# Expert stage of a routed feed-forward block: unrolled slots, alternating half tiles, and the next weight offset read beside the weight copy

**Profile.** One profiled execution on the slowest core, in us unless ns is written; L12 is line 12 of the kernel. 1 busy time (PEld: TensorE's weight loads), 2 busy tenths in 40 slices (PEclk: granted clock), 3 DMA queues, 4 the chain that ended last, 5 costly groups with the idle time before them and its releaser, 6 DMA issues.

```text
span 356.6 us, 8659 instructions
## 1 busy us (share of the span) xinstructions
PE 326.3 (91%) x2578; PEld 300.3 (84%) x2578; DVE 279.2 (78%) x1115; ACT 223.1 (63%) x477; POOL 193.2 (54%) x224
## 2 busy tenths in 40 slices
PE   2799999999999999999988998897899999999980
PEld 2388788889888988899868898887799999999980
DVE  5378898898889888988979877778777777777750
ACT  2488987798779877987685676633334445344320
POOL 5016457644664567445723555764557656557651
PEclk9999999999999999999999999999999999999996
DMA  3383124347662657943429324499546555443300
GB/s 112 95 279 107 32 68 132 121 109 102 140 128 101 107 139 226 206 120 128 120 61 318 137 91 130 137 325 301 145 148 177 148 164 167 135 150 98 94 18 1
DMA packets 34487, 49.20 MB, mean 138 GB/s; under 512 B 4320, under 2 KB 26115, under 8 KB 34448
## 3 DMA queue, kind: packets, MB, share of 16 engines
q1 hardware_dynamic: 27504, 31.74, 35.8%
q0 software_dynamic: 6368, 16.92, 12.8%
q10 hardware_dynamic: 576, 0.07, 0.1%
HBM read 28.21 MB, written 20.96 MB: 138 GB/s over the span
## 4 chain that ended last, share of the span: by engine, by line
PE 66%; DVE 14%; issue 6%; ACT 5%; DMA 3%; DVEq 2%; SPq 1%; POOLq 0%; POOL 0%; ACTq 0%
PE mixed L638 13%; PE mixed L535 12%; PE flipped L522 6%; PE side L489 3%; PE scores L512 3%; PE scores L510 3%; PE scores L511 3%; PE side L555 3%; PE side L479 2%; PE flipped L621 2%; PE scores L621 2%; PE side L547 2%; PE flipped L622 2%; PE scores L622 2%; PE flipped L620 2%
## 5 line engine op out<-in xcount | busy, mean ns | idle before, releaser
L1414 POOL DMA_INDIRECT sorted_rows<-payload,slots x64 | 63.3, 989 | 79.4 <-DVE slots L1059 64.5
L1442 POOL DMA_INDIRECT out_dram<-y_out,tokens x71 | 75.4, 1061 | 46.7 <-DVE y_out L1112 30.0
L638 PE MATMUL mixed<-down_slot,hidden 128*128 128x128 f32 x568 | 70.2, 276 | 2.7 <-ACT hidden L819 2.5
L638 PEld LDWEIGHTS mixed<-down_slot,hidden 128*128 128x128 f32 x568 | 66.5, 192 | 3.2 <-ACT hidden L819 2.9
L535 PE MATMUL mixed<-v_sb,probs_t 128*128 128x128 f32 x512 | 69.0, 278 | 0.0
L760 ACT ACTIVATE probs<-scores,row_max 128x512 f32<-128x512 f32 x64 | 44.0, 687 | 35.0 <-DVE row_max L952 33.6
L535 PEld LDWEIGHTS mixed<-v_sb,probs_t 128*128 128x128 f32 x512 | 62.2, 192 | 0.2
L952 DVE TENSOR_REDUCE row_max<-scores 128x1 f32<-128x512 f32 x64 | 44.1, 688 | 18.3 <-PE scores L512 18.2
L803 ACT ACTIVATE f_hi<-side 128x256 fp32r<-128x256 f32 (+1 forms) x39 | 14.3, 365 | 50.7 <-PE side L598 50.7
L1080 DVE CAST up_slot<-w_parts 128x1024 fp32r x39 | 27.2, 697 | 21.8 <-issue 15.6
L522 PE MATMUL flipped<-ident,probs 128*128 128x128 f32 x256 | 39.0, 275 | 0.4 <-ACT probs L760 0.3
(11 more groups left out here) (189 smaller groups left out, 765.0 us busy)
## 6 DMA issues: line engine op xcount, KB each, us to landing
rows<-sorted_rows SPq DMA_DIRECT2D x32, 388.0 KB, 3.4
x_tile<-in_L_attn_inputs_dram SPq DMA_DIRECT2D x16, 256.0 KB, 3.1
payload<-stored_gates SPq DMA_DIRECT2D x16, 256.0 KB, 9.3
sorted_rows<-pad_rows SPq DMA_DIRECT2D x9, 388.0 KB
w_parts<-in_L_ffn_W_dram SPq DMA_DIRECT2D x1, 2048.0 KB, 10.3
rows<-sorted_rows SPq DMA_DIRECT2D x7, 194.0 KB, 2.4
out_dram<-y_out,tokens POOLq DMA_INDIRECT x71, 2.7
gate<-stored_gates SPq DMA_DIRECT2D x16, 64.0 KB, 5.6
```

The costliest lines, as they stand in the source:

```text
L638: last = nc.tensor.matmul(mixed[k % 2][:, u * H:(u + 1) * H], hidden[:, k % 2, f, u * P:(u + 1) * P], down_slot[:, k % 3, f, :], start=(f ...
L1414: nc.gpsimd.indirect_dma_start(rows_dram, bass.IndirectOffsetOnAxis(ap=slots[:, c:c + 1], axis=0), payload[:, b.q, j, :], None).then_inc(s ...
L1442: nc.gpsimd.indirect_dma_start(out_rows, bass.IndirectOffsetOnAxis(ap=tokens[:, k % RING, u:u + 1], axis=0), y_out[:, k % RING, u, :], Non ...
```

**Old kernel.**

- time, median of 3: 359.42 us (358.67 to 359.94)
- time of the profiled execution: 358.41 us
- its span in the profile: 356.6 us
- TensorE busy: 91%
- VectorE busy: 78%
- ScalarE busy: 63%
- GpSimd busy: 54%
- down matmul (L638), 568 of them: 276 ns each, overlapped
- weight copy into up_slot (L1080), 39: 697 ns each
- gate multiply (L1105), 71: 340 ns each
- output scatter (L1442), 71: 1061 ns each on GpSimd
- chain that ended last: TensorE 66%, VectorE 14%, issue 6%, ScalarE 5%, DMA 3%

**Computes.**

```python
h = _layernorm(x) * (1 + ca) + sa
x = x + ga * attention(h)                 # Q = K = V = h @ Wq + bq
h = _layernorm(x) * (1 + cb) + sb
route = sigmoid(h @ Wr + br)              # 8 experts
for e in range(8):
    mask = (argmax(route) == e)
    out = out + mask * (gelu(h @ W1[e], approximate=False) @ W2[e])
x = x + gb * out * max(route)
```

**Change tried.** Every engine's expert-stage slots are written out with tile numbers known when the program is built; the hardware loops and the register arithmetic that went with them are gone. The seven half tiles are no longer tiles 32 to 38 but tiles 26, 28, ... 38, and the full ones 27, 29, ... 37 lie between them. On VectorE the offset of tile t+1 is read after the copies of tile t have been issued, and no longer at the head of tile t+1's own copies; tiles 12 and 26 are excepted, since their plans may not be ready, and read their offset in place. The wait for the plan moves to the copy of tile 12.

```diff
-        FFN_FROM, FFN_TO = EARLY // RING, (FULL - 2) // RING
-        def ffn_slots(eng, slot, first):
-            for k in range(first, RING * FFN_FROM):
-                slot(0, k)
-            with eng.Fori(FFN_FROM, FFN_TO) as i:
-                for k in range(RING):
-                    slot(i, k)
-            for k in range(RING * FFN_TO, TILES + 1):
-                slot(0, k)
+        def ffn_slots(slot, first):
+            for k in range(first, TILES + 1):
+                slot(k)
+        HALF_TILES = range(TILES - 2 * HALVES + 1, TILES, 2)
         def parts(t):
-            return 2 if not isinstance(t, int) or t < FULL else 1
+            return 1 if t in HALF_TILES else 2
+        def halves_till(t):
+            return sum(n < t for n in HALF_TILES)
...
-            with sp.Fori(EARLY // RING, FULL // RING) as i:
-                for k in range(RING):
-                    load(i, k)
...
+            for t in range(EARLY, TILES):
+                if t == HALF_TILES[0]:
+                    sp.wait_ge(half_plan_ready, 1)
+                load(t)
...
-                w = dve.value_load(mine, min_val=0, max_val=(E - 1) * F)
+                if t == EARLY:
+                    dve.wait_ge(plan_ready, 1)
+                if t == HALF_TILES[0]:
+                    dve.wait_ge(half_plan_ready, 1)
+                load_offset(t)
+                w = offsets[t]
                 wait(dve, up_done, 2 * (t - 1))
                 nc.vector.tensor_copy(up_slot[...], w1_parts[... bass.ds(w * 2, 2 * F)]).then_inc(up_filled, 1)
                 wait(dve, down_done, t - 2)
                 nc.vector.tensor_copy(down_slot[...], w2_sb[:, bass.ds(w, F)]).then_inc(down_filled, 1)
+                if t + 1 not in (EARLY, HALF_TILES[0]):
+                    load_offset(t + 1)
...
-                wait_apart(pool, y_ready, t + 1)
+                wait(pool, y_ready, t + 1)
```

More of the change, by code:

```diff
@@ L296, in wait @@
         def wait(eng, s, value):
-            if not isinstance(value, int) or value > 0:
+            if value > 0:
                 eng.wait_ge(s, value)
[L301 to L307, removed]
         def real(b):
@@ L314, in attention_slots @@
                 slot(k)
-        FFN_FROM, FFN_TO = EARLY // RING, (FULL - 2) // RING
-        def ffn_slots(eng, slot, first):
-            for k in range(first, RING * FFN_FROM):
-                slot(0, k)
-            with eng.Fori(FFN_FROM, FFN_TO) as i:
-                for k in range(RING):
-                    slot(i, k)
-            for k in range(RING * FFN_TO, TILES + 1):
-                slot(0, k)
+        def ffn_slots(slot, first):
+            for k in range(first, TILES + 1):
+                slot(k)
         def real_tile(t):
-            return not isinstance(t, int) or 0 <= t < TILES
+            return 0 <= t < TILES
+        HALF_TILES = range(TILES - 2 * HALVES + 1, TILES, 2)
         def parts(t):
-            return 2 if not isinstance(t, int) or t < FULL else 1
+            return 1 if t in HALF_TILES else 2
+        def halves_till(t):
+            return sum(n < t for n in HALF_TILES)
         def scattered_till(t):
@@ L396, in load_early, with load @@
                 sp.dma_start(rows[:, t % RING, :, :], tile_at(first)).then_inc(rows_loaded[t % RING], 16)
-            def load(i, k):
-                t = RING * i + k
+            def load(t):
                 wait(sp, y_ready, t - RING + 1)
[L402 to L409, removed]
+                if parts(t) == 1:
+                    n = halves_till(t)
+                    first = sp.value_load(half_row[0:1, n:n + 1], min_val=0, max_val=E * REGION)
+                    sp.dma_start(rows[:, t % RING, 0, :], rows_dram[bass.ds(first, P), :]
+                                 ).then_inc(rows_loaded[t % RING], 16)
+                else:
+                    n = t - EARLY - halves_till(t)
+                    first = sp.value_load(tile_row[0:1, n:n + 1], min_val=0, max_val=E * REGION)
+                    sp.dma_start(rows[:, t % RING, :, :], tile_at(first)).then_inc(rows_loaded[t % RING], 16)
             for k in range(-2, B - 2):
@@ L587, in places, with flip_rows @@
                 last.then_inc(places_ready, 1)
-            def flip_rows(i, k):
-                t = RING * i + k
+            def flip_rows(t):
                 if not real_tile(t):
                     return
-                pe.wait_ge(rows_loaded[k % RING], 16 * (i + k // RING + 1))
-                if isinstance(t, int) and t == 0:
+                pe.wait_ge(rows_loaded[t % RING], 16 * (t // RING + 1))
+                if t == 0:
                     pe.wait_ge(v_ready, B)
@@ L597, in flip_rows, with up @@
                 for u in range(parts(t)):
-                    last = nc.tensor.transpose(side[1][:, u * P:(u + 1) * P], rows[:, k % RING, u, 0:H], ident[:])
+                    last = nc.tensor.transpose(side[1][:, u * P:(u + 1) * P], rows[:, t % RING, u, 0:H], ident[:])
                 last.then_inc(f_flipped, 1)
-            def up(i, k):
-                t = RING * i + k
+            def up(t):
                 if not real_tile(t):
@@ L606, in up @@
                 pe.wait_ge(up_filled, t + 1)
-                if isinstance(t, int) and t == 0:
+                if t == 0:
                     pe.wait_ge(exp_done, B * J)
-                if isinstance(t, int) and t == 1:
+                if t == 1:
                     pe.wait_ge(probs_t_ready, B * J)
@@ L615, in up, with down @@
                 for f in range(KF):
-                    bank = (scores, flipped)[k % 2][f // chunks]
+                    bank = (scores, flipped)[t % 2][f // chunks]
                     o = bank[:, (f % chunks) * width:(f % chunks + 1) * width]
[L618 to L622, removed]
+                    hi = up_slot[:, t % 2, 0, f * P:(f + 1) * P]
+                    lo = up_slot[:, t % 2, 1, f * P:(f + 1) * P]
+                    nc.tensor.matmul(o, hi, f_lo[:, t % 2, 0:width], start=True, stop=False)
+                    nc.tensor.matmul(o, lo, f_hi[:, t % 2, 0:width], start=False, stop=False)
+                    last = nc.tensor.matmul(o, hi, f_hi[:, t % 2, 0:width], start=False, stop=True)
                     if f % chunks == chunks - 1:
                         last.then_inc(up_done, chunks // 2)
-            def down(i, k):
-                t = RING * i + k
+            def down(t):
                 if not real_tile(t):
@@ L637, in down @@
                     for f in range(KF):
-                        last = nc.tensor.matmul(mixed[k % 2][:, u * H:(u + 1) * H],
-                                                hidden[:, k % 2, f, u * P:(u + 1) * P],
-                                                down_slot[:, k % 3, f, :], start=(f == 0), stop=(f == KF - 1))
+                        last = nc.tensor.matmul(mixed[t % 2][:, u * H:(u + 1) * H],
+                                                hidden[:, t % 2, f, u * P:(u + 1) * P],
+                                                down_slot[:, t % 3, f, :], start=(f == 0), stop=(f == KF - 1))
                 last.then_inc(down_done, 1)
@@ L650, in slot @@
                 if ending:
-                    flip_rows(0, 0)
+                    flip_rows(0)
                 score(now, 2)
@@ L659, in slot @@
                 if ending:
-                    flip_rows(0, 1)
+                    flip_rows(1)
                 flip_probs(now, 2)
@@ L666, in slot @@
                 if ending:
-                    up(0, 0)
+                    up(0)
                 mix(now, 2)
@@ L672, in _, with ffn_slot @@
             attention_slots(slot)
[L674 to L677, removed]
+            def ffn_slot(k):
+                flip_rows(k + 2)
+                up(k + 1)
+                down(k)
             last_but_one, last_one = batch_at(B - 2), batch_at(B - 1)
@@ L681, in _ @@
             router(last_but_one)
-            down(0, 0)
+            down(0)
             flip_h2(last_but_one)
-            up(0, 1)
+            up(1)
             places(last_but_one)
-            flip_rows(0, 2)
-            down(0, 1)
+            flip_rows(2)
+            down(1)
             flip_xn2(last_one)
-            up(0, 2)
+            up(2)
             router(last_one)
-            flip_rows(0, 3)
-            down(0, 2)
+            flip_rows(3)
+            down(2)
             flip_h2(last_one)
-            up(0, 3)
+            up(3)
             places(last_one)
-            flip_rows(0, 4)
-            down(0, 3)
+            flip_rows(4)
+            down(3)
             pe.wait_ge(seen_ready, B + 1)
             nc.tensor.matmul(side[0][:, 0:E], ones[:], seen[:], start=True, stop=True).then_inc(counts_ready, 1)
-            flip_rows(0, 5)
-            up(0, 4)
-            ffn_slots(pe, ffn_slot, 4)
+            flip_rows(5)
+            up(4)
+            ffn_slots(ffn_slot, 4)
         @block.scalar
@@ L802, in split_hi, with gelu @@
                 wait(act, up_done, 2 * (t - 1))
```

(130 more changed lines are left out.)

16 lines of the change are left out of this document (7 added, 9 removed).

**Estimate beforehand.** VectorE was taken to bound the expert stage until about 263 us, TensorE from there to the last matmul. A gain of 2.3 us less 1.6 us at the end gave 0.7 us less, 358.7 us, range 356.9 to 360.3 us.

**Effect.**

| | before | after |
|---|---|---|
| time, median of 18 executions | 359.10 us (358.33 to 359.94) | 360.64 us (359.11 to 361.45) |
| time of the profiled execution | 358.41 us | 361.69 us |
| its span | 356.6 us | 360.0 us |

The account below looks back on a forecast made before the run.

Parts of the forecast that it names:

- The end: Behind the last matmul: tile 37, now full, adds a second multiply (0.35 us) and a third scatter (1.3 us), about 1.6 us lost.
- The saturated stretch: From about 263 us to the last matmul: TensorE busy 10.00 of 10 us, so the change buys nothing there.
- The offset read: Two slots ahead of 242 us: reading under the copy saves 0.4 to 1 us each, some 1.4 us together.
- the load's own issue: At tile 12's load: without its loop SyncE may issue it about 0.3 us sooner.
- The gain: Before TensorE is the limit: offset reads 1.4 us, load issue 0.3 us, slots after it 0.5 us, about 2.3 us gained.
- The strongest way to the other side: Around 242 us padding writes or TensorE set the time: gain only 0.5 us, end 1.6 us longer, 360.5 us.

**Why the prediction was wrong.**

The forecast was 358.7 us, 0.7 us faster than 359.42 us, as the difference of a gain of 2.3 us around the plan and a loss of 1.6 us at the end. The kernel became 1.5 us slower: 360.64 against 359.10 us. **The main cause is that the loss at the end came in full while the gain was cancelled.** A full tile next to last puts 1.6 us behind the last matmul; the earlier offset read does win 1.7 us, but it lets TensorE stand idle for 3.2 us in one piece, and the half clock after that costs 1.6 us. Together that is 1.6 - 1.7 + 1.6 = 1.5 us. With the long wait filled, and so without the half clock, the changed kernel takes 359.10 us, which is inside the forecast range of 356.9 to 360.3 us: it is the clock, a term that the sum did not have, that puts the time outside.

**The end, right in mechanism and size.** It was said that tile 37, now full, adds a second gate multiply and a third scatter, 1.6 us, behind a last matmul that does not move. From the start of the last matmul to that of the last scatter the profile has 2.28 us before and 3.93 us after, 1.65 us more: three scatters 1.29 us apart in place of two. With the offset read in place, alternating took 360.86 us and half tiles last 359.30 us, 1.6 us apart. With the early read it was 360.64 and 358.95 us.

**The saturated stretch, right.** It was said that from 263 us on nothing of the change can help, since TensorE is busy 10.00 of 10 us in full tiles and in half tiles. It still is, with about 91 matmuls in 10 us in either order. The alternation balances nothing that was out of balance, and written-out slots alone, with half tiles last and the offset in place, took 359.30 us against 359.19 us, ratio 1.0002 (0.9986 to 1.0018).

**The offset read, right on VectorE and wrong in what it releases.** The step that failed is: reading the offset under the copy saves some 1.4 us ahead of tile 5's output, which releases SyncE to the padding writes and then tile 12's load. VectorE won even more, 2.6 us at that output, and with 0.3 us from the load's own issue tile 12 should have come 1.7 us sooner; TensorE flipped it 0.68 us sooner. But SyncE had waited for outputs only three times there, 1.9 us in all and 0.7 us at most. As soon as VectorE was faster, SyncE's own register reads and DMA issues, 1.1 to 1.8 us from one issue to the next, set the time of the last padding write. And its twelve reads took 6.1 us in place of 4.4 us, so that the write went out just 0.36 us sooner, as much as the whole row of issues began sooner. The reads are longer in all five kernels with the early offset read (5.9 to 6.3 us) and in none of the three without it (4.4 us each). The chain of waits of the kernel before ran from VectorE through SyncE, which is true of that execution, but a chain does not show how close the next limit is. The table of SyncE's waits does: 1.9 us. That the issues are the limit is shown by moving them: with three, three and two padding writes behind three early loads, and not two behind each of four, tile 12 was loaded 1.0 us sooner and the kernel took 358.40 us, against 359.10 us with the long wait filled; neither profile shows half clock before the last matmul.

**The clock, missing from the sum.** The prediction had the early tiles finish sooner and tile 12 follow them. TensorE did finish them sooner, tile 12's rows did not come, and its wait there grew from 1.05 us to 3.20 us. Then the granted clock stood at half for about 3.4 us, while the engine had work. With 20 idle transposes put into that wait the clock stayed full and the kernel took 359.10 us in place of 360.64 us (ratios 0.9996 and 1.0040): 1.6 us, for more work. The profiles agree on the place: from the flip of tile 12 to the last matmul it was 91.48 us, with the wait filled 89.92 us. The Trainium skill, on its page "TensorE: Matmul & The Clock Gate", section "Terms", prices time at the low clock as that time times one minus the granted share; by that, an estimate, 3.4 us at one half cost 1.7 us, and the run agrees with 1.6 us.

**The gain, smaller than forecast.** It was put at 2.3 us. The kernel with the wait filled, which has the early read and no half clock, against the one with the offset in place, is 0.9996 against 1.0044: 0.48% or 1.7 us. By the two intervals this is some 1.1 to 2.4 us, so the times alone do not exclude 2.3. One profile of each gives 1.3 us: 0.7 up to the flip of tile 12, for which 1.7 was forecast, and 0.6 behind it, for which 0.5 was. In the changed kernel the clock takes it back: 360.64 us with the early read and 360.86 us without it.

The strongest way to the other side named in the prediction, 360.5 us with a gain of 0.5 us since something other than the offset read sets the time around 242 us, gave nearly the measured time, in part by luck. Its long end is what happened, and its doubt about the limit around 242 us was right. But it had padding writes or TensorE in that place, where it was SyncE's issues, and its gain of 0.5 us stands against 1.7 us of gain less 1.6 us of half clock, of which it says nothing.

Two things stay open. Why SyncE's register reads take longer when VectorE reads its offset under the copy was not tried; VectorE is denser in work then, and its own reads fall at other times, and the runs do not separate the two. And with half tiles last, one profiled execution waited 2.93 us for tile 12, kept full clock and took 357.47 us. That most of the others (358.32 to 359.95 us) lost the clock would fit their times and their mean clock of 0.986 to 0.987 against 0.991, but it is not shown: the kernel with the wait filled has the same mean clock, 0.987, in a profile without such a stretch. What decides between 2.93 us with full clock and 3.20 us with half is open too.

**What to carry to other kernels.**

Before an engine on the chain is made faster, add up how long the next engine in the chain really waits for it: from the first to the last of these waits no more can be given back than their sum, here 1.9 us, however much faster the first engine becomes. Work that a busy engine gets sooner can leave it one long wait in place of several short ones, so read the granted clock in the windows behind the longest wait, and either break the wait up (here 358.40 us) or fill it (359.10 us). And where output transfers that are issued one by one follow the last matmul, put the smallest tiles last: one full tile next to last cost 1.6 us here.

**What the runs showed of the hardware.**

- The length of one wait of TensorE at the same place and the clock behind it, one profile each: 0.90, 1.05 and 1.66 us, full clock; 2.93 us, full clock; 3.20 and 3.21 us, half clock for about 3.4 us. Three waits of at most 1.60 us, 3.6 us in all, left the clock full, and so did the long wait with 20 transposes in it.
- At half clock (258 to 260 us of the changed kernel) 11 matmuls with their weight loads ran in 2 us, at full clock, in the same place with the wait filled, 20.
- Between DMAs whose address is read into a register SyncE needed 1.1 to 1.8 us from one issue to the next in the changed kernel: the read took 0.27 to 0.90 us, the issue 0.37 to 0.41 us. The same twelve reads took 4.4 us in the three kernels where VectorE reads its offset in place and 5.9 to 6.3 us in the five where it reads it under the copy.
- GpSimd issued back-to-back scatters of 128 rows 1.29 us apart. With a full tile just ahead of the last two half ones it was still issuing when the first of these was ready, and the last scatter came 2.93 us after the start of the last matmul in place of 2.28 us.
